# Aggregation one step later with a ring of four row buffers, and the shared expert's second product moved ahead of it

## The diff under test

`near`, `idx` and `flags` get four buffers in place of two, `mean_diag` gets two. PE's aggregation and projection in step i are those of tile i-1, and all that follows them is one step later too, on every engine (`LAG` 5). In PE's program the second product of the shared expert stands ahead of the aggregation. ACT copies the projection (`z_sb`) behind the normalised row and its transpose, where it stood ahead of them. Eight semaphores a buffer for the gathers become two, each for four transfers. SyncE loads `x_sb` one step later than `xn_sb`.

```diff
-        near = tsb("near", [P, 2, NBR, D])
-        idx = [tsb(f"idx{s}", [P, NBR], u32) for s in range(2)]
+        near = tsb("near", [P, 4, NBR, D])
+        idx = [tsb(f"idx{s}", [P, NBR], u32) for s in range(4)]
...
-        near_in = [[sem(f"near_in{s}_{k}") for k in range(NBR)] for s in range(2)]
+        near_in = [[sem(f"near_in{s}_{half}") for half in range(2)] for s in range(4)]
...
-        LAG = 4
+        LAG = 5
...
POOL, step(i, valid); near_whole of i.back(1) stays ahead of this
-                        if k == 2 and valid(2):
-                            second_root(i.back(2))
+                        if k == 2 and valid(3):
+                            second_root(i.back(3))
...
ACT, step(i, valid)
-                if valid(1):
-                    t = i.back(1)
+                if valid(2):
+                    t = i.back(2)
                     act.wait_ge(sums_done, t.n + 1)
                     if t.at_least(1):
                         act.wait_ge(proj_done, t.n)
                     act.activation(sums_t[:, :, :], ps_sums, ACT.Copy).then_inc(sums_copied, 1)
...
-                if valid(1):
-                    t = i.back(1)
-                    act.wait_ge(proj_done, t.n + 1)
-                    if t.at_least(1):
-                        act.wait_ge(z_read, t.n)
-                    act.activation(z_sb[:, :], ps_z[:, :], ACT.Copy).then_inc(z_copied, 1)
-                if valid(2):
-                    t = i.back(2)
+                if valid(3):
+                    t = i.back(3)
                     act.wait_ge(shift_done, t.n + 1)
...
+                if valid(2):
+                    t = i.back(2)
+                    act.wait_ge(proj_done, t.n + 1)
+                    if t.at_least(1):
+                        act.wait_ge(z_read, t.n)
+                    act.activation(z_sb[:, :], ps_z[:, :], ACT.Copy).then_inc(z_copied, 1)
...
DVE, find(i)
-                if i.at_least(2):
-                    dve.wait_ge(sums_done, i.n - 1)
+                if i.at_least(4):
+                    dve.wait_ge(sums_done, i.n - 3)
...
DVE, step(i, valid)
-                    gate_hidden(i.back(3))
-                if valid(4):
-                    add_shared(i.back(4))
-                if valid(2):
-                    row_shift(i.back(2))
+                    row_shift(i.back(3))
...
PE, step(i, valid); behind the first shared-expert product
-                if valid(0):
-                    t = i
-                    s, s4 = t.slot(2), t.slot(4)
+                if valid(4):
+                    t = i.back(4)
+                    pe.wait_ge(ht_copied, t.n + 1)
+                    if t.at_least(1):
+                        pe.wait_ge(base_done, t.n)
+                    for h in range(IC):
+                        last = pe.matmul(ps_y, lhsT=h_t[:, h, :], rhs=ws2_sb[:, h, :],
+                                         start=(h == 0), stop=(h == IC - 1))
+                    last.then_inc(y_done, 1)
+                if valid(1):
+                    t = i.back(1)
+                    s4 = t.slot(4)
...
-                            if h == 0:
-                                pe.wait_ge(near_in[s][k], 16 * (t.round(2) + 1))
+                            if h == 0 and k % 4 == 0:
+                                pe.wait_ge(near_in[s4][k // 4], 64 * (t.round(4) + 1))
...
                     last.then_inc(sums_done, 1)
-                if valid(3):
-                    t = i.back(3)
-                    pe.wait_ge(ht_copied, t.n + 1)
-                    ...
-                if valid(0):
-                    t = i
+                if valid(1):
+                    t = i.back(1)
                     pe.wait_ge(sums_copied, t.n + 1)
```

More of the change, by code:

```diff
@@ L168, in graph_moe_kernel @@
         full = tsb("full", [P, ROUNDS], bf16)
-        flags = tsb("flags", [1, 2, ROUNDS], i32)
+        flags = tsb("flags", [1, 4, ROUNDS], i32)
         count = tsb("count", [P, 1])
@@ L176, in graph_moe_kernel @@
         any_nb = tsb("any_nb", [P, 4, 1])
-        mean_diag = tsb("mean_diag", [P, P])
+        mean_diag = tsb("mean_diag", [P, 2, P])
         z_sb = tsb("z_sb", [P, 2 * D])
@@ L415, in x_load, with xn_load @@
                     sp.wait_ge(x_read, i.n - 3)
+                    apart(sp)
+                sp.dma_start(x_sb[:, i.slot(4), :], x[bass.ds(i.n * P, P), :]).then_inc(x_in[i.slot(4)], 16)
+            def xn_load(i):
+                if i.at_least(4):
                     sp.wait_ge(sums_done, i.n - 3)
                     apart(sp)
-                sp.dma_start(x_sb[:, i.slot(4), :], x[bass.ds(i.n * P, P), :]).then_inc(x_in[i.slot(4)], 16)
                 sp.dma_start(xn_sb[:, i.slot(4), :], xn_d[bass.ds(i.n * P, P), :]).then_inc(xn_in[i.slot(4)], 16)
-            x_load(Tile(0, 0))
+            xn_load(Tile(0, 0))
             adj_load(Tile(0, 2))
@@ L427, in step @@
                 if valid(-1):
-                    x_load(i.back(-1))
-                if valid(3):
-                    t = i.back(3)
+                    xn_load(i.back(-1))
+                if valid(0):
+                    x_load(i)
+                if valid(4):
+                    t = i.back(4)
                     sp.wait_ge(ranks_copied, t.n + 1)
@@ L439, in step @@
                       .then_inc(row_out[t.slot(4)], 16)
-                if valid(4):
-                    t = i.back(4)
+                if valid(5):
+                    t = i.back(5)
                     sp.wait_ge(base_done, t.n + 1)
@@ L544, in gather_more @@
                 for k in range(NBR):
-                    gather(near[:, t.slot(2), k, :], idx_more[:, k:k + 1], more_in[k], ALU.add)
+                    gather(near[:, t.slot(4), k, :], idx_more[:, k:k + 1], more_in[k], ALU.add)
                 for k in range(NBR):
@@ L555, in step @@
                     apart(pool)
-                    some = pool.value_load(flags[0:1, t.slot(2), 0:1], min_val=0, max_val=P)
+                    some = pool.value_load(flags[0:1, t.slot(4), 0:1], min_val=0, max_val=P)
                     with pool.If(some > 0):
-                        for k in range(NBR):
-                            pool.wait_ge(near_in[t.slot(2)][k], 16 * (t.round(2) + 1))
+                        for half in range(2):
+                            pool.wait_ge(near_in[t.slot(4)][half], 64 * (t.round(4) + 1))
                         gather_more(t)
-                        again = pool.value_load(flags[0:1, t.slot(2), 1:2], min_val=0, max_val=P)
+                        again = pool.value_load(flags[0:1, t.slot(4), 1:2], min_val=0, max_val=P)
                         with pool.If(again > 0):
                             with pool.Fori(1, ROUNDS) as r:
-                                again = pool.value_load(flags[0:1, t.slot(2), bass.ds(r, 1)], min_val=0, max_val=P)
+                                again = pool.value_load(flags[0:1, t.slot(4), bass.ds(r, 1)], min_val=0, max_val=P)
                                 with pool.If(again > 0):
@@ L572, in step @@
                     for k in range(NBR):
-                        gather(near[:, i.slot(2), k, :], idx[i.slot(2)][:, k:k + 1], near_in[i.slot(2)][k])
-                        if k == 2 and valid(2):
-                            second_root(i.back(2))
-                elif valid(2):
-                    second_root(i.back(2))
+                        gather(near[:, i.slot(4), k, :], idx[i.slot(4)][:, k:k + 1], near_in[i.slot(4)][k // 4])
+                        if k == 2 and valid(3):
+                            second_root(i.back(3))
+                elif valid(3):
+                    second_root(i.back(3))
             run_steps(pool, STEPS, NT, LAG, step)
@@ L642, in zero_near @@
             def zero_near(i):
-                if i.at_least(2):
-                    act.wait_ge(sums_done, i.n - 1)
-                act.activation(near[:, i.slot(2), :, :].rearrange("p k d -> p (k d)"),
+                if i.at_least(4):
+                    act.wait_ge(sums_done, i.n - 3)
+                act.activation(near[:, i.slot(4), :, :].rearrange("p k d -> p (k d)"),
                                zeros[:, 0:1].to_broadcast([P, NBR * D]), ACT.Copy).then_inc(near_zeroed, 1)
@@ L680, in step @@
                     act.wait_ge(inv_done, i.n + 1)
-                    if i.at_least(1):
-                        act.wait_ge(sums_done, i.n)
-                    act.activation(mean_diag[:, :], ident[:, :], ACT.Copy, scale=inv_cnt[:, :])\
+                    if i.at_least(2):
+                        act.wait_ge(sums_done, i.n - 1)
+                    act.activation(mean_diag[:, i.slot(2), :], ident[:, :], ACT.Copy, scale=inv_cnt[:, :])\
                        .then_inc(diag_done, 1)
@@ L889, in find @@
                 link.did(dve.tensor_scalar(any_nb[:, i.slot(4), :], count[:, :], 1.0, None, ALU.min))
-                if i.at_least(2):
-                    dve.wait_ge(sums_done, i.n - 1)
+                if i.at_least(4):
+                    dve.wait_ge(sums_done, i.n - 3)
```

(49 more changed lines are left out.)

## The program it belongs to

```python
Ab = A > 0                                            # A: 8192 x 8192 int32, 2 ones a row on average
keep = Ab & (jnp.cumsum(Ab.astype(jnp.int32), axis=1) <= 64)
cnt = keep.sum(axis=1, keepdims=True)
nb_mean = (keep.astype(X.dtype) @ X) / jnp.maximum(cnt, 1.0)      # X = layernorm(x), 8192 x 256
xj = jax.nn.leaky_relu(nb_mean @ W_nb.T + b_nb)
xi = jax.nn.leaky_relu(X @ W_line.T + b_line)
x = x + xi + jnp.where(cnt > 0, xj, 0)
xf = layernorm(x)                                     # then the router, top 8 of 64, 512 slots an expert
shared = jax.nn.silu(xf @ ws1) * (xf @ ws3) @ ws2
x = x + experts(xf) + shared
```

## Baseline

| quantity | value |
|---|---|
| median of 3 runs | 2474.62 us (2468.87 to 2477.88) |
| profiled execution, its own time | 2470.32 us |
| span of its profile | 2468.6 us |
| PE, DVE busy share of the span | 85%, 73% |
| ACT, POOL busy share of the span | 61%, 54% |
| mean granted PE clock | 0.952 |
| first window 60 to 120 us, PE busy | 21.12 us |
| window 1200 to 2400 us, PE busy | 1161.77 us |

### Its profile

One profiled execution on the slowest core, in us unless ns is written; L12 is line 12 of the kernel. 1 busy time (PEld: TensorE's weight loads), 2 busy tenths in 40 slices (PEclk: granted clock), 3 DMA queues, 4 the chain that ended last, 5 costly groups with the idle time before them and its releaser, 6 DMA issues.

```text
span 2468.6 us, 39490 instructions
## 1 busy us (share of the span) xinstructions
PE 2086.8 (85%) x11841; PEld 1684.4 (68%) x11841; DVE 1793.8 (73%) x3458; ACT 1507.2 (61%) x1989; POOL 1343.2 (54%) x1195
## 2 busy tenths in 40 slices
PE   0389848886588298898969999999999999999997
PEld 0266536654366166666638888888888888888886
DVE  5599958889498778999737676666766666666663
ACT  5688648875577377878525555555555555555553
POOL 0365445544455355555524666766566556565664
PEclk9999969999799699999979999999999999999998
DMA  8988738876488467888335666666666656666663
GB/s 347 375 322 328 292 130 313 328 294 245 164 316 328 165 232 296 318 324 321 112 130 136 160 150 161 154 160 153 148 161 150 158 146 154 155 157 150 158 152 35
DMA packets 239549, 523.24 MB, mean 212 GB/s; under 512 B 56230, under 2 KB 158055, under 8 KB 204508
## 3 DMA queue, kind: packets, MB, share of 16 engines
q1 hardware_dynamic: 162060, 428.09, 46.5%
q0 software_dynamic: 77184, 92.56, 20.3%
q10 hardware_dynamic: 80, 0.02, 0.0%
HBM read 510.74 MB, written 63.06 MB: 232 GB/s over the span
## 4 chain that ended last, share of the span: by engine, by line
PE 61%; DVE 11%; issue 11%; DMA 7%; POOL 5%; ACT 4%; POOLq 1%; DVEq 1%; SPq 0%; ACTq 0%
PE bank L1300 15%; PE bank L1302 14%; PE bank L1301 14%; DVE idx L893 7%; DMA near<-xn_d,idx 5%; PE bank L1246 5%; POOL near L523 4%; PE bank L1228 3%; PE bank L1256 2%; PE bank L1335 2%; ACT sign_sb L652 2%; PE bank L1268 2%; DVE idx_more L922 1%; DVE sign_sb L915 1%; DMA near<-xn_d,idx_more 1%
## 5 line engine op out<-in xcount | busy, mean ns | idle before, releaser
L523 POOL DMA_INDIRECT near<-xn_d,idx x512 | 526.7, 1029 | 518.1 <-issue 246.4
L893 DVE FIND_INDEX8 idx<-ones,sign_sb 128x8 uint32<-128x8200 bf16 x64 | 556.4, 8694 | 0.0
L652 ACT ACTIVATE sign_sb<-adj_sb,minus_half 128x8192 bf16<-128x8192 int32 x64 | 455.3, 7114 | 89.8 <-DVEq L942 85.4
L597 POOL DMA_INDIRECT gathered<-rows_d,slot_ids x256 | 290.0, 1133 | 390.0 <-DVE slot_ids L1095 280.4
L617 POOL DMA_INDIRECT out<-y_sb,add_ids x256 | 433.1, 1692 | 107.4 <-issue 86.1
L733 ACT ACTIVATE silu<-bank 128x512 f32<-128x512 f32 x256 | 151.9, 594 | 452.8 <-PE bank L1302 452.8
L1300 PE MATMUL bank<-slots_high,w_high 128*128 128x512 f32 x1024 | 406.9, 397 | 11.3 <-issue 9.4
L1302 PE MATMUL bank<-slots_high,w_low 128*128 128x512 f32 x1024 | 400.7, 391 | 0.0
L1301 PE MATMUL bank<-slots_low,w_high 128*128 128x512 f32 x1024 | 400.1, 391 | 0.0
L1246 PE MATMUL bank<-mean_diag,near 128*128 128x128 f32 x2048 | 270.1, 287 | 153.0 <-POOLq L567 122.5
L1114 DVE TENSOR_TENSOR eh_sb<-silu,bank 128x512 f32<-128x512 f32 x256 | 175.4, 685 | 269.1 <-ACT silu L733 269.1
(11 more groups left out here) (141 smaller groups left out, 3402.7 us busy)
## 6 DMA issues: line engine op xcount, KB each, us to landing
adj_sb<-in_adj SPq DMA_DIRECT2D x256, 1024.0 KB
w_sb<-in_w SPq DMA_DIRECT2D x192, 512.0 KB, 4.0
rows_d<-row SPq DMA_DIRECT2D x64, 160.0 KB
sign_sb<-in_x SPq DMA_DIRECT2D x8, 1024.0 KB, 8.1
xn_d<-adj_sb SPq DMA_DIRECT2D x8, 1024.0 KB, 7.9
x_sb<-in_x SPq DMA_DIRECT2D x64, 128.0 KB
xn_sb<-xn_d SPq DMA_DIRECT2D x64, 128.0 KB
near<-xn_d,idx POOLq DMA_INDIRECT x512, 6.2
```

The source lines that it names most:

```text
L523: pool.indirect_dma_start(out=out_ap, out_offset=None, in_=xn_d, in_offset=bass.IndirectOffsetOnAxis(idx_ap, 0), bounds_check=T - 1, oob_i ...
L597: pool.indirect_dma_start(out=gathered[s][:, q, :], out_offset=None, in_=rows_d, in_offset=bass.IndirectOffsetOnAxis(slot_ids[t.slot(4)][: ...
L652: act.activation(sign_sb[:, i.slot(2), 0:T], adj_sb[:, i.slot(2), :], ACT.Sign, bias=minus_half[:, :], scale=1.0, accum_out=sign_sum[:, i. ...
L893: dve.max_index(idx[s][:, :], ones8[:, :], sign_sb[:, s, :]).then_inc(idx_ready, 1)
```

## A guess before measuring

PE was taken as the bound, its period being its work plus its program's waits. Calm steps -43 us, second-search tiles -15 us and filling and draining +10 us gave -48 us: 2426 us, range 2392 to 2458 us.

## Timing with the edit

Change in run time: -1.5%.

| | before | after |
|---|---|---|
| median | 2471.74 us (4 runs) | 2433.88 us (4 runs) |
| ratio of the two | | 0.9846, 95% interval 0.9828 to 0.9865 |
| profiled execution, its own time | 2470.32 us | 2433.2 us |
| span of its profile | 2468.6 us | 2431.5 us |
| PE, DVE busy share | 85%, 73% | 85%, 74% |

What follows compares the result with a forecast made beforehand.

Steps and rivals of the forecast that it cites:

- What bounds a step before the change: Calm steps of the token phase: PE, busy 14.3 us of 15.9 us, is the nearer bound; DVE is busy 14.0 us.
- The row's wait of 1.17 us a step: PE's transposes wait for ACT's normalised row, behind the copy of the projection; this wait goes, about 1.2 us a step.
- The gathered rows' wait: PE's wait for gathered rows, 0.5 us a step, goes, since they have a whole step more to land.
- The early product brings back a wait of 1.0 us: With the 1.89 us product run earlier, PE idles some 1.0 us a step while ACT copies the sums.
- From 15.9 to 15.2 us a step, -43 us: Calm steps: 1.2 + 0.5 - 1.0 = 0.7 us saved a step, 43 us for some 61 steps.
- Three tiles with a second search, -15 us: DVE's wait for the late product goes, most returns through POOL's root behind extra gathers; 5 us saved for each tile.
- One more step, +10 us: Filling and draining one more step of the tile loop costs about 10 us.

## Review

### Why the prediction was right, and where it was not

The prediction was 2426 us (2392 to 2458), faster; 2433.88 us was measured, against 2471.74 us before. The direction, the size and the range hold. The account behind them holds only in part.

**What bounds a step before the change: half seen.** The prediction took PE for the bound, as the engine with the most busy time, and added up its waits. The chain of the kernel before shows a second limit, a circle over two steps: search, eight gathers, landing, aggregation, second product, the addition of the base on DVE, and the search after the next, 31.5 us for two steps. From 100 to 1100 us the chain passes the landing 16 times and PE's wait for ACT's row 17 times, so neither limit set the step alone.

**The row's wait of 1.17 us a step counts as a gain: wrong as put, and the failed step.** With ACT's order changed alone, the kernel took 2475.21 us against 2471.78 us (ratio 0.9981 to 1.0028). PE's wait for the row fell by 50 us, and its wait for gathered rows and DVE's for the second product grew by 33 us and 29 us. From 100 to 1100 us the chain passed the row not once any more, and the landing 21 times: the circle took over. The wait is worth something only once the lag has broken the circle: with the lag alone the kernel took 2454.91 us, with lag and ACT's order 2432.59 us.

**The gathered rows' wait goes: right.** On PE's weight load it fell from 31.5 us to 0.7 us. But its price was not the 0.5 us a step that PE showed; the same landing also held DVE through the late product.

**The early product brings back a wait of 1.0 us: the wait is there, with 0.69 us a step, but it costs nothing.** With the product put back behind the aggregation the time was 2432.59 us, and 2433.88 us with it ahead. PE had room: its program with this wait takes 14.4 us, and DVE and POOL need 14.8 us a step. Where PE has no room the wait does cost: with the early product and ACT's old order the kernel took 2489.17 us, 34 us over the one with the lag and both old orders (2454.91 us).

**From 15.9 to 15.2 us a step, -43 us: mis-sized at both ends.** The 15.9 us came from a stretch of 180 us that holds one of the four steps where the programs jump back, 21.8 us long. The plain steps went from 15.4 to 14.8 us in the median and gave 26.6 us, the four where the programs jump back 5.4 us. The new bound, unseen in the prediction, is DVE's search with the root that POOL issues behind three gathers: with the root behind the first gather the step is 14.4 us and the kernel 2398.29 us.

**Three tiles with a second search, -15 us: right in kind, too large.** Measured were 5.1 us. The reason why most of the wait returns was seen rightly, the root behind the extra gathers: DVE waits 16.9 to 17.4 us for it. With those gathers put behind the root a wait of 17.4 us comes one step later, and the time, 2430.35 us, is almost the same.

**One more step, +10 us: half right.** Behind the last search it costs 10.0 us, but the first two steps give 9.6 us back, as the first searches find free row buffers. The steps gave 21 us less than was counted (37 us of 58 us), and this unexpected gain made up for 10 us of it. That the sum came within 8 us is in part luck: the range held, and the account of the largest term did not.

To find the engine with the highest occupancy and then what blocks it in its gaps is the way of the Trainium skill, page "Perfetto Trace Analysis", sections "Identifying the Most-Contended Engine" and "Optimization Strategy"; for TensorE the page warns that matmul busy time is no good measure of how close it is to its limit. PE was busiest here at 85%, and taking away its regular gap of 1.17 us alone changed nothing, as a circle of the same length stood behind it.

The main cause of the measured gain, stated outright: the aggregation one step later, with its buffers, takes the landing of the gathered rows off the way from one search to the search after the next. That alone gives 17 us (2454.91 us). The four buffers and the lag were not tried apart. With the lag alone PE is the next bound, with a step of 14.6 us, or 16.3 us where its eight-matmul product takes 5.40 us in place of 3.70 us at a granted clock of 0.90 in place of 1.00. ACT's order takes PE's wait for the row away and gives another 22 us (2432.59 us). The early second product gives nothing. What is not settled is how much the granted clock adds in each of these kernels: the slow ones among the 64 products were 18 before, 7 after, 7 with ACT's order alone, 22 with the lag alone, 13 with lag and ACT's order and 20 with the early product and the old order, and no run held the clock fixed.

### What to carry to other kernels

Where several engines run fixed programs over tiles of different ages, follow the chain from one instruction to its next occurrence, over two or three steps if need be, before adding up waits. Ask also what the second longest way is: here a wait that lay on the chain in 17 places was worth nothing alone, because a circle as long stood behind it. Steps that alternate while their sum in pairs stays can be the sign of a circle over two steps; look at the granted clock too, for in the kernel with the lag alone PE's steps alternate between 14.6 and 16.3 us through the clock. After a circle is broken, ask which one is next and which small operation in it stands behind bulk work on a queue: a root of 0.8 us behind two more gathers cost as much here as the whole change brought (2433.88 us against 2398.29 us with the root behind the first gather).

### What the runs showed that I had not expected

A reordering that is harmless beside one order can be costly beside another: with the lag and ACT's new order the early product changed nothing (2433.88 us against 2432.59 us), and with the lag and ACT's old order it cost 34 us and gave 2489.17 us, slower than the kernel without any of the changes. There PE's program and both hand-overs to ACT stand in one line of 15.4 us, and a product of 5.4 us in place of 3.70 us at a lower granted clock makes it 17.1 us, nine times in a row. And the first gather of POOL after extra gathers started 6.7 us after the end of the last of those (with the extra gathers put behind the root), as its program waits for their landing.
